# A two-layer conditioned transformer on eight cores: gelu in finer steps, a conditioning weight in halves, new orders of work

## The chip, the cores and the metric

The kernel runs on one Trainium2 chip with eight cores. Sixteen sequences of 256 tokens by 256 channels are split two to a core, and the cores exchange nothing. The metric is device time in microseconds, and the slowest of the eight cores sets it.

## The reference

Two transformer layers follow each other. Both take their scales and shifts from a conditioning vector of 256 numbers per sequence. Cut to what matters:

```python
# layer 0
tp = swiglu(cond @ w_t1 + b_t1) @ w_t2 + b_t2          # 256 -> 512 -> 256 -> 1024
shift1, scale1, shift2, scale2 = split(tp, 4)
h = rmsnorm(x, g1) * (1 + scale1) + shift1
x = x + mha(h)                                          # 16 heads of 16, rope, softmax
h = rmsnorm(x, g2) * (1 + scale2) + shift2
x = x + swiglu(h @ w_fc + b_fc) @ w_fo + b_fo           # 256 -> 2048 -> 1024 -> 256
# layer 1
mod = silu(cond) @ ada_w.T + ada_b                      # 1536: shift, scale, gate, twice
h = layernorm(x) * (1 + scale_a) + shift_a
x = x + gate_a * mha(h, padding mask)
h = layernorm(x) * (1 + scale_m) + shift_m
x = x + gate_m * (gelu_tanh(h @ fc1.T + b) @ fc2.T + b) # 256 -> 1024 -> 256
```

The first half of tp (shift1, scale1) is needed for the first attention, the second half (shift2, scale2) only for the first feed-forward.

## The kernel before, in words

Each engine follows an order written out by hand in the table ORDER (lines 62 to 170). An entry such as `b01.st.12` names a stream, a layer, a sequence, a kind of step and a number. Streams: a is the first half of attention (norm, qkv, rope, row maxima of the scores), b its second half (exponentials, values, projection), f a feed-forward, g the last feed-forward (layer 1, sequence 1), c the conditioning, w the splitting of the layer 0 feed-forward weight into two halves of 16 bits. Engines meet only through semaphores. An engine that waits for one holds up all that stands behind it in its own column.

**The start.** SyncE loads, in this order: the conditioning vector, the biases as columns (b_col), w_t1, the qkv bias, x of sequence 0, w_t2 (two row blocks of 512 KB), w_qkv (two of 384 KB), and then the rest. TensorE multiplies the vector by w_t1 (t1, L856), VectorE copies the result to rows (t1e), TensorE transposes it (t1t), VectorE adds the bias (t1b), ScalarE takes a tanh (t1tanh), VectorE forms the gated product (t1act). Then comes w_t2 (t2, 16 matmuls of 256 columns over both halves of tp), a copy (t2e), transposes (t2t), and on VectorE mods0, which makes the scales and shifts; mods0.0 are those of the attention, mods0.1 those of the feed-forward. x goes through squares (ScalarE, L485), stats (VectorE, L659), a power on GpSimd (L418), rstd (L682 to L685), norm (L693), transposes (turn_x, L913), and h (L495 and L730). Then qkv.0 to qkv.3 (L922). The larger conditioning product of layer 1 (ada, adae, adat, mods1, gates) follows between the attention's steps. Where TensorE would be idle, `warm` steps (L868) run a matmul of no use, 35 in all.

**The middle.** The scores of one sequence are reduced to maxima on VectorE (L803), the exponentials are on ScalarE (L539), in eight slots of probs. Two banks pX take the transposed scores, so st.n (L1009) waits for exponential n-2. GpSimd makes the low halves of the weight (wlo, L431), half or all of rope's sine products (sin, L458), and x plus bias (xb, L450), which the residual (res, L714) needs.

**The end.** For f10 and g11, TensorE makes 8 blocks of 128 hidden units. Before, a step fc.n makes blocks 2n and 2n+1 in one PSUM bank; two banks alternate. ScalarE adds the bias (xs, L561, two of 256 columns), squares (sq, L566), VectorE makes the argument (arg, L833), ScalarE a tanh (L570), VectorE the product (hid, L842), and fo.n (L1087) multiplies by the second weight. Buffers work and xs have two slots each. The residual res (L710, L714) of the two token tiles follows, and the output's DMAs.

Of the kernel before, what the change touches and what calls it, by code (L numbers as in the profile page):

```python
# [56 lines left out]
def scored(n):  # L57
# [6 lines left out]
        c00.warm.0 c00.t1.0 c00.warm.0 c00.t1t.0 c00.warm.0 c00.warm.0 c00.warm.0 c00.warm.0 c00.warm.0  # L64
        c00.warm.0 c00.warm.0 c00.t2.0 c00.warm.0 c00.warm.0 c00.warm.0 c00.t2t.0 a00.turn_x.0 a00.qkv.0
        a00.qkv.1 a00.qkv.2 a00.qkv.3 c00.ada.0 a00.turn.0 c00.warm.0 c00.warm.0 c00.warm.0 c00.warm.0
        c00.warm.0 c00.warm.0 c00.warm.0 a00.turn.1 a00.turn.2 a00.turn.3 a00.score.0 a00.score.1 c00.adat.0
        a00.score.2 a00.score.3 a00.score.4 c00.warm.0 c00.warm.0 c00.warm.0 c00.warm.0 a00.score.5
# [5 lines left out]
        b00.proj.0 b00.proj.1 a01.turn.0 c00.warm.0 c00.warm.0 c00.warm.0 c00.warm.0 c00.warm.0 c00.warm.0  # L74
        c00.warm.0 c00.warm.0 c00.warm.0 c00.warm.0 c00.warm.0 f00.turn_x.0 a01.turn.1 a01.turn.2 a01.turn.3
        f00.fc.0 a01.score.0 a01.score.1 a01.score.2 f00.fc.1 f00.fc.2 a01.score.3 a01.score.4 a01.score.5
        f00.fc.3 a01.turn.4 f00.fc.4 a01.score.6 a01.score.7 b01.st.0 b01.st.1 a01.score.8 f00.fc.5 f00.fc.6
        a01.score.9 b01.st.2 b01.st.3 a01.turn.5 f00.fc.7 a01.score.10 a01.score.11 b01.st.4 b01.st.5
# [1072 lines left out]
```

## Time and profile before

| | us |
|---|---|
| median of 3 runs (213.3 to 214.01) | 213.97 |
| the profiled execution | 213.93 |
| its span, slowest core (core 2) | 212.2 |
| spans of the cores | 209.2 to 212.2 |
| TensorE busy on core 2 | 186.3 (88%) |
| VectorE busy | 135.6 (64%) |
| ScalarE busy | 112.7 (53%) |
| GpSimd busy | 37.1 (18%) |

The span runs from the first to the last instruction of one core; the difference from the time of the execution, 1.7 us, lies around it. A core's granted clock is TensorE's: 1.0 is 2.4 GHz, and the other level is half of it. All times inside a trace count from the start of that core's span.

### The profile page before, as it was taken

The page shows a single profiled execution, that of the slowest core. Times are in us where ns is not written, and L with a number is a line of the kernel's source. Part 1 is how long each engine was busy: PE and PEld are TensorE (multiplying, and loading weights), DVE is VectorE, ACT ScalarE, POOL GpSimd, SP SyncE. Part 2 cuts the span into 40 slices and gives each one's busy share as a digit, 9 for nine tenths or more (in the row PEclk, how much of TensorE's full clock was granted, in tenths as well). Part 3 has the DMA queues.
Part 4 walks back from the last instruction along what each step waited for, and adds up shares of the span by engine and source line. Part 5 has one row for each costly group of instructions (what it writes and reads, how often), then busy time and mean ns, then how long its engine had stood idle before and what let it go on. Part 6 is the DMA issues. An engine that isn't in the chain of part 4 may idle for free.

```text
span 212.2 us, 3614 instructions; the slowest of 8 cores (209.2 to 212.2 us)
## 1 busy us (share of the span) xinstructions
PE 186.3 (88%) x1373; PEld 116.2 (55%) x1373; DVE 135.6 (64%) x341; ACT 112.7 (53%) x225; POOL 37.1 (18%) x40
## 2 busy tenths in 40 slices
...
DMA packets 7314, 13.15 MB, mean 62 GB/s; under 512 B 1272, under 2 KB 4860, under 8 KB 7298
## 3 DMA queue, kind: packets, MB, share of 16 engines
...
q14 instruction: 5, 0.04, 0.1%
...
## 4 chain that ended last, share of the span: by engine, by line
PE 64%; DVE 11%; ACT 11%; issue 5%; POOL 5%; DMA 3%; SPq 0%; ACTq 0%; DVEq 0%; POOLq 0%
PE pF L1079 10%; PE pF L942 10%; PE pS L922 8%; PE pV L1021 7%; PE pX L1009 5%; ACT probs L539 4%; PE pF L922 4%; DVE neg_max L803 3%; DMA probs<-in_t 3%; PE pS L994 3%; PE pT L922 2%; PE pS L981 2%; POOL w_fc_lo L431 2%; POOL rope_s L458 2%; PE pX L1087 2%
## 5 line engine op out<-in xcount | busy, mean ns | idle before, releaser
L539 ACT ACTIVATE probs<-pX 128x512 f32<-128x512 f32 x64 | 35.6, 601 | 15.5 <-PE pX L1009 15.2
L803 DVE TENSOR_REDUCE neg_max<-pS 128x2 f32<-128x512 f32 x44 | 29.4, 684 | 5.8 <-PE pS L994 5.1
L1079 PE MATMUL pF<-w_fo,hidden 128*128 128x256 f32 x96 | 22.2, 384 | 0.0
L1009 PE MATMUL pX<-qT,kT 64*128 64x256 f16 x128 | 19.5, 283 | 2.8 <-ACT probs L539 1.1
L1021 PE MATMUL pV<-probs,v_ones 128*32 128x256 f32 x256 | 18.5, 410 | 1.1 <-ACT probs L539 0.9
L1079 PEld LDWEIGHTS pF<-w_fo,hidden 128*128 128x128 f32 x96 | 17.8, 190 | 3.1 <-issue 0.8
L994 PE MATMUL pS<-kT,qT 64*128 64x256 f16 x88 | 16.0, 285 | 1.6 <-DVE neg_max L803 0.9
L922 PE MATMUL pS<-w_qkv,h_a 128*128 128x512 f32 x32 | 15.9, 618 | 0.0
L450 POOL TENSOR_TENSOR xb<-x,gate 128x512 f32<-128x512 f32 x4 | 5.1, 1268 | 56.7 <-DVE x L714 56.7
L1009 PEld LDWEIGHTS pX<-qT,kT 64*128 64x128 f16 x128 | 6.5, 95 | 13.6 <-ACT probs L539 6.9
L552 ACT ACTIVATE hidden<-pF,half_gate_b 128x256 f32<-128x256 f32 x16 | 7.6, 474 | 11.8 <-PE pF L942 11.6
L803 DVE TENSOR_REDUCE neg_max<-pT 128x2 f32<-128x512 f32 x20 | 13.6, 682 | 0.1
L942 PE MATMUL pF<-h_hi,w_fc_hi 128*128 128x256 f16 x64 | 12.4, 275 | 0.6 <-ACT h_f L495 0.4
L942 PE MATMUL pF<-h_lo,w_fc_hi 128*128 128x256 f16 x64 | 12.2, 273 | 0.1
L942 PE MATMUL pF<-h_hi,w_fc_lo 128*128 128x256 f16 x64 | 12.2, 273 | 0.0
L1021 PEld LDWEIGHTS pV<-probs,v_ones 128*32 128x32 f32 x256 | 6.9, 113 | 7.9 <-issue 3.3
L530 ACT ACTIVATE qT<-pT 128x512 f16<-128x512 f16 (+1 forms) x12 | 9.0, 746 | 4.2 <-PE pT L981 4.0
L868 PE MATMUL pF<-idle 128*128 128x512 f16 x35 | 10.2, 420 | 1.0 <-DVE idle L578 1.0
L418 POOL TENSOR_TENSOR rs_a<-rs_a,minus_half 128x2 f32<-128x2 f32 x5 | 3.5, 701 | 36.9 <-DVE rs_a L675 24.4
L495 ACT ACTIVATE h_a<-pS,mods 128x256 f32<-128x256 f32 x5 | 2.8, 563 | 12.5 <-PE pS L913 7.8
L922 PE MATMUL pT<-w_qkv,h_a 128*128 128x256 f32 x32 | 9.0, 405 | 0.0
L994 PEld LDWEIGHTS pS<-kT,qT 64*128 64x128 f16 x88 | 5.4, 96 | 6.6 <-DVE neg_max L803 3.3
...
## 6 DMA issues: line engine op xcount, KB each, us to landing
w_fc<-in_fc SPq DMA_DIRECT2D x4, 512.0 KB, 10.5
w_fo<-in_fo SPq DMA_DIRECT2D x2, 1024.0 KB, 13.2
w_qkv<-in_qkv SPq DMA_DIRECT2D x4, 384.0 KB, 10.4
hidden<-in_ada SPq DMA_DIRECT2D x1, 1536.0 KB, 14.5
...
x<-in_x SPq DMA_DIRECT2D x2, 256.0 KB, 9.9
```

Source lines behind the costliest of these rows:

```text
L450: pool.tensor_tensor(xb[s][:], src[:], over_tiles(bias), ALU.add).then_inc(sem(f"{stream}_xb"), 1)
L530: act.activation(dst, src, ACT.Copy).then_inc(sem(f"a_keep{n}"), 1)
L539: act.activation(probs[:, n % PRING].rearrange("p k t -> p (k t)"), pX[n % 2][:, :], ACT.Exp, scale=SCALE).then_inc(sem("b_exp"), 1)
L552: act.activation(work[stream][:, n % 2, 0:TOK], fc_bank[stream][n % 2][:, TOK:2 * TOK], ACT.Tanh, scale=0.5, bias=half_gate_b[:, n:n + 1]) ...
L803: dve.tensor_reduce(neg_max[:, t, 2 * p + e:2 * p + e + 3:2], tiles(use_bank(("score", n))[:, :]), AX.X, ALU.max, negate=True).then_inc(se ...
L868: pe.matmul(pF[1][:, :], idle[:], idle[:].unsqueeze(1).to_broadcast([P, 4, P]), start=True, stop=True)
L922: ins = pe.matmul(dst, l, r, start=(n == 0), stop=(n == len(pairs) - 1))
L942: ins = pe.matmul(dst, w[:, k, cols], moving[:, k], start=(first and k == 0), stop=(last and k == KT - 1))
L994: ins = pe.matmul(use_bank(("score", n))[:, i * TOK:(i + 1) * TOK], qT[s][rows, p + i, t * P:(t + 1) * P], kT[s][rows, p + i], start=True, ...
L1009: ins = pe.matmul(pX[n % 2][:, k * TOK:(k + 1) * TOK], kT[s][rows, n // 2, k * P:(k + 1) * P], qT[s][rows, n // 2], start=True, stop=True)
L1021: ins = pe.matmul(pV[32 * j:32 * j + 32, (n % 2) * TOK:(n % 2 + 1) * TOK], v_ones[s][:, k, h], probs[:, h % PRING, k], start=(k == 0), sto ...
L1079: ins = pe.matmul(pF[t][:, 0:D], hid["f"][:, k, t * P:(t + 1) * P], weights["fo", layer][:, k], start=(k == 0), stop=(k == HT - 1))
```

## The change

1. Last feed-forward (g11). Each block m of 128 hidden units gets its own bank, in turn pS[0], pS[1], pT; TensorE waits for the xs of block m-3. Steps of sq, arg, tanh and hid are five instead of four: three of two blocks, then two of one block. Their buffers are the two slots of g and the two of f. The order on ScalarE is xs, sq, xs, sq, tanh, ... instead of both xs ahead of both sq. xb of g11 waits until its normalised rows are made. res of f10 stands ahead of g11's arg steps on VectorE.
2. w_t2 is loaded and used in two column halves: the first half before w_qkv, the second behind it. t2, t2e and t2t have a step for each half, and t2.1 stands ahead of qkv.0 on TensorE. w_t1 is the first load, ahead of the conditioning vector and b_col.
3. New order tables. In the start, ScalarE does the squares ahead of the tanh of the conditioning, VectorE stats ahead of silu, t1b and t1act. adat goes from behind score.1 to behind turn.7, with four warm steps ahead of it; gates goes ahead of turn_x of a01; mods1 goes between the two norms. GpSimd does xb of b00 behind sin of a01, where it was ahead of wlo.2. There are 35 warm steps again, in other places. Other moves are by a step or two.

```diff
 "PE":
-        b00.st.11 a00.turn.7 b00.st.12 b00.st.13 b00.values.2 b00.st.14 b00.st.15 a01.turn_x.0 c00.gates.0
-        b00.values.3 a01.qkv.0 b00.heads.0 a01.qkv.1 b00.on_turn.0 a01.qkv.2 a01.qkv.3 b00.on_turn.1
+        c00.warm.0 c00.t1.0 c00.warm.0 c00.warm.0 c00.warm.0 c00.t1t.0 c00.warm.0 c00.warm.0 c00.warm.0
+        c00.warm.0 c00.warm.0 c00.t2.0 c00.t2t.0 a00.turn_x.0 c00.warm.0 c00.t2.1 a00.qkv.0 a00.qkv.1 a00.qkv.2
+        a00.qkv.3 c00.warm.0 c00.t2t.1 c00.warm.0 c00.warm.0 c00.warm.0 c00.warm.0 c00.ada.0 a00.turn.0
...
+        b00.st.11 a00.turn.7 c00.warm.0 c00.warm.0 c00.warm.0 c00.warm.0 c00.adat.0 b00.st.12 b00.st.13
+        b00.values.2 b00.st.14 b00.st.15 c00.gates.0 a01.turn_x.0 b00.values.3 a01.qkv.0 b00.heads.0
+        a01.qkv.1 a01.qkv.2 b00.on_turn.0 b00.on_turn.1 a01.qkv.3 b00.proj.0 b00.proj.1 c00.warm.0
...
 "DVE":
-        c00.silu.0 c00.wide.0 c00.t1e.0 c00.t1b.0 c00.t1act.0 a00.stats.0 a00.rstd.0 a00.norm.0 c00.t2e.0
-        a00.norm.1 c00.mods0.0 a00.h.1 a00.cos.0 c00.mods0.1 a00.sin.0 a00.cos.1 a00.sin.1 a00.qkr.0
+        c00.wide.0 c00.t1e.0 a00.stats.0 c00.silu.0 c00.t1b.0 c00.t1act.0 a00.rstd.0 a00.norm.0 c00.t2e.0
+        a00.norm.1 c00.mods0.0 a00.h.1 c00.t2e.1 a00.cos.0 a00.sin.0 a00.cos.1 a00.sin.1 a00.qkr.0
+        a00.rows.0 a00.qkr.1 c00.adae.0 a00.rows.1 c00.mods0.1 a00.keep.1 a00.keep.3 a00.smax.0 a00.smax.1
...
+        a00.slots.3 a01.stats.0 a01.rstd.0 a01.norm.0 c00.mods1.0 a01.norm.1 a01.h.1 c00.gates.0 b00.on.0
+        b00.on.1 a01.cos.0 a01.cos.1 a01.qkr.0 b00.res.0 b00.res.1 a01.rows.0 f00.stats.0 a01.qkr.1
...
+        f10.res.1 g11.arg.0 g11.arg.1 g11.hid.0 g11.arg.2 g11.hid.1 g11.arg.3 g11.hid.2 g11.arg.4 g11.hid.3
 "ACT":
-        c00.tanh.0 c00.t1tanh.0 a00.squares.0 a00.squares.1 a00.h.0 a00.qk.0 a00.qk.1 a00.v.0 a00.hi.0
+        a00.squares.0 a00.squares.1 c00.tanh.0 c00.t1tanh.0 a00.h.0 a00.qk.0 a00.qk.1 a00.v.0 a00.hi.0
...
+        b11.o.1 f10.tanh.2 f10.tanh.3 g11.h.0 g11.xs.0 g11.sq.0 g11.xs.1 g11.sq.1 g11.tanh.0 g11.xs.2
+        g11.sq.2 g11.tanh.1 g11.xs.3 g11.sq.3 g11.sq.4 g11.tanh.2 g11.tanh.3 g11.tanh.4
 "Pool":
-        c00.bias.0 a00.pow.0 a00.sin.0 a00.sin.1 w00.wlo.0 w00.wlo.1 a01.pow.0 b00.xb.0 w00.wlo.2 w00.wlo.3
-        a01.sin.0 a01.sin.1 b01.xb.0 f00.pow.0 f00.xb.0 b10.xb.0 a10.pow.0 f01.pow.0 f01.xb.0 b11.xb.0
+        c00.bias.0 a00.pow.0 a00.sin.0 a00.sin.1 w00.wlo.0 w00.wlo.1 a01.pow.0 w00.wlo.2 w00.wlo.3 a01.sin.0
+        a01.sin.1 b00.xb.0 b01.xb.0 f00.pow.0 f00.xb.0 b10.xb.0 a10.pow.0 f01.pow.0 f01.xb.0 b11.xb.0
@@
+        def g_bank(m):
+            return (pS[0], pS[1], pT)[m % 3][:, 0:TOK]
+        def g_piece(n):
+            if n < FC_STEPS[1] - 1:
+                cols, ms = slice(0, 2 * TOK), slice(2 * n, 2 * n + 2)
+            else:
+                m = n + FC_STEPS[1] - 1
+                cols, ms = slice((m % 2) * TOK, (m % 2 + 1) * TOK), slice(m, m + 1)
+            step = ms.start // 2
+            place = "g" if step < 2 else "f"
+            return work[place][:, step % 2, cols], xs[place][:, step % 2, cols], ms
@@
+            load(w_t1, a["t1"].rearrange("(k p) n -> p k n", p=P), "t1_in")
             load(cond[:], a["cond"].rearrange("(k p) s -> p k s", p=P), "cond_in")
             load(b_col[:], a["b_col"], "cols_in")
-            load(w_t1, a["t1"].rearrange("(k p) n -> p k n", p=P), "t1_in")
...
-                load(w_t2[k], a["t2"][k * P:(k + 1) * P, :], f"t2_{k}_in")
+                load(w_t2[k][:, 0:2 * D], a["t2"][k * P:(k + 1) * P, 0:2 * D], "t2_0_in")
             for k in range(KT):
                 load_rows("qkv", 0, k, 0, 3 * D)
+            for k in range(KT):
+                load(w_t2[k][:, 2 * D:4 * D], a["t2"][k * P:(k + 1) * P, 2 * D:4 * D], "t2_1_in")
@@
                 elif kind == "xb":
+                    if stream == "g":
+                        pool.wait_ge(sem("g_xn"), TT)
@@
                 elif kind == "t2":
-                    for k in range(KT):
-                        pe.wait_ge(sem(f"t2_{k}_in"), 16)
+                    pe.wait_ge(sem(f"t2_{n}_in"), 16 * KT)
                     pe.wait_ge(sem("t1_act"), 1)
-                    spread(pX[0], w_t2, act_wide, 2 * P, "t2_mm")
+                    after(pe, "t2_rows", n)
+                    spread(pX[0], [w[:, 2 * D * n:2 * D * (n + 1)] for w in w_t2], act_wide, P, "t2_mm")
@@
+                        if stream == "g":
+                            dst = g_bank(m[e])
+                            if m[e] == 2:
+                                pe.wait_ge(sem("a_max"), HEADS * 4)
+                            elif m[e] > 2:
+                                pe.wait_ge(sem("g_xs"), m[e] - 2)
@@
-                        for k in 2 * n, 2 * n + 1:
+                        for k in range(HT)[g_piece(n)[2]]:
```

## Rows read from the trace of the kernel before

**Rows 1.** The page: busy time, share, instructions; then the chain's shares by engine.
```profile
PE 186.3 (88%) x1373; PEld 116.2 (55%) x1373; DVE 135.6 (64%) x341; ACT 112.7 (53%) x225; POOL 37.1 (18%) x40
...
PE 64%; DVE 11%; ACT 11%; issue 5%; POOL 5%; DMA 3%; SPq 0%; ACTq 0%; DVEq 0%; POOLq 0%
```
**Rows 2.** Spans and mean granted TensorE clock of three cores.
```profile
core 2: 212.2 us, clock 0.984
...
core 5: 209.2 us, clock 1.000
...
core 7: 210.7 us, clock 0.990
```
**Rows 3.** The chain that ended last, its start: start us, us, what.
```profile
1.73 5.84 DMA probs<-in_t
7.70 1.08 PE pX L856 x16
...
15.80 0.57 ACT h_a L495
...
16.61 4.52 PE pS L922 x10
```
**Rows 4.** DMA issues on core 2: tile, count, KB each, us from issue to landing.
```profile
cond<-in_cond SPq DMA_DIRECT2D x1, 2.0 KB, 1.8
...
x<-in_x SPq DMA_DIRECT2D x1, 256.0 KB, 5.9
...
w_qkv<-in_qkv SPq DMA_DIRECT2D x1, 384.0 KB, 10.2
```
**Rows 5.** Timeline of SyncE's issues: start us, us, engine, line, operation, count.
```profile
2.88 0.40 SPq L345 DMA_DIRECT2D x<-in_x  x1
...
4.30 1.44 SPq L345 DMA_DIRECT2D w_qkv<-in_qkv  x2
```
**Rows 6.** Core 2 by windows: engines' busy us; clock, DMA share and GB/s come last.
```profile
3.00:4.00 1.00, 0.00 (x0) 0.00 (x0) 0.92 (x3) 0.00 (x0) 1.00 (x2) 1.00 1.07 25
```
**Rows 7.** Timeline of core 2, squares, t1act and stats in the start.
```profile
10.14 0.40 ACT L485 ACTIVATE xn_a<-x 128x256 f32<-128x256 f32 x1
...
10.67 0.22 DVE L619 TENSOR_TENSOR act_wide<-t_act,t 128x64 f32<-128x64 f32 x1
...
11.07 0.17 DVE L659 TENSOR_SCALAR rs_a<-sums_a 128x2 f32<-128x2 f32 x1 [0.17 <-ACT xn_a L485]
```
**Rows 8.** Timeline of core 2: warm steps, adat, st.12 behind turn.7, wlo.2.
```profile
26.66 1.67 PE L868 MATMUL pF<-idle 128*128 128x512 f16 x7
...
31.38 0.55 PE L862 MATMUL pF<-id,cond_rows 128*128 128x128 f32 x3
...
46.83 0.87 PE L1009 MATMUL pX<-qT,kT 64*128 64x256 f16 x4 [0.74 <-ACT qT L530]
...
51.62 4.21 POOL L431 TENSOR_TENSOR w_fc_lo<-w_fc,w_fc_hi 128x1024 f16<-128x1024 f32 x2 [5.08 <-ACT w_fc_hi L476]
```
**Rows 9.** Timeline of core 2: GpSimd's xb and pow, and VectorE beside them.
```profile
45.35 1.21 DVE L682 TENSOR_TENSOR rs_a<-rs_a 128x2 f32<-128x2 f32 x1 [0.81 <-POOL rs_a L418]
...
59.93 1.26 POOL L450 TENSOR_TENSOR xb<-x,b_row 128x512 f32<-128x512 f32 x1
60.49 0.42 DVE L714 SCALAR_TENSOR_TENSOR x<-pX,xb 128x256 f32<-128x256 f32 x1 [1.12 <-PE pX L922]
...
62.62 1.07 POOL L418 TENSOR_TENSOR rs_f<-rs_f,minus_half 128x2 f32<-128x2 f32 x1 [1.42 <-DVE rs_f L659]
```
**Rows 10.** Waits of TensorE between 68 and 194 us: us in total, times, longest.
```profile
PE pV L1021 <- ACT probs L539: 0.9, 1, 0.9
```
**Rows 11.** Timeline of core 2, the end.
```profile
193.87 7.14 PE L922 MATMUL pS<-h_a,w_fc 128*128 128x256 f32 x32 [0.73 <-DVE h_a L730]
...
205.42 3.72 PE L1087 MATMUL pX<-w_fo,probs 128*128 128x256 f32 x16 [0.57 <-DVE probs L842]
...
208.31 0.42 DVE L710 SCALAR_TENSOR_TENSOR x<-pX,gate 128x256 f32<-128x256 f32 x1 [0.76 <-PE pX L1087]
...
209.64 0.42 DVE L714 SCALAR_TENSOR_TENSOR x<-x,xb 128x256 f32<-128x256 f32 x1
```

More of the change, by code:

```diff
@@ L63 @@
     "PE": """
[L64 to L68, printed above, removed]
@@ L74 @@
[L74 to L78, printed above, removed]
@@ new lines @@
+        a01.turn.0 c00.warm.0 c00.warm.0 c00.warm.0 c00.warm.0 c00.warm.0 c00.warm.0 c00.warm.0 c00.warm.0
+        f00.turn_x.0 a01.turn.1 a01.turn.2 a01.turn.3 f00.fc.0 a01.score.0 a01.score.1 a01.score.2 f00.fc.1
+        f00.fc.2 a01.score.3 a01.score.4 a01.score.5 f00.fc.3 a01.turn.4 f00.fc.4 b01.st.0 b01.st.1
+        a01.score.6 a01.score.7 f00.fc.5 f00.fc.6 b01.st.2 b01.st.3 a01.score.8 a01.score.9 a01.turn.5
+        f00.fc.7 a01.score.10 a01.score.11 b01.st.4 b01.st.5 b01.values.0 a01.score.12 a01.score.13 b01.st.6
@@ new lines @@
+        b01.st.7 f00.fo.0 a01.turn.6 f00.fo.1 b01.st.8 b01.st.9 a01.score.14 a01.score.15 b01.values.1
+        b01.st.10 b01.st.11 f00.fo.2 a01.turn.7 f00.fo.3 b01.st.12 b01.st.13 b01.values.2 b01.st.14
+        b01.st.15 b01.values.3 a10.turn_x.0 b01.heads.0 a10.qkv.0 b01.on_turn.0 a10.qkv.1 b01.on_turn.1
+        b01.proj.0 b01.proj.1 a10.qkv.2 a10.qkv.3 a10.turn.0 a10.turn.1 a10.turn.2 a10.turn.3 f01.turn_x.0
+        a10.score.0 a10.score.1 f01.fc.0 f01.fc.1 a10.score.2 a10.score.3 a10.score.4 f01.fc.2 f01.fc.3
@@ L106 @@
-        b00.on.1 a01.cos.1 a01.qkr.0 b00.res.0 b00.res.1 a01.rows.0 f00.stats.0 a01.qkr.1 f00.rstd.0
-        f00.norm.0 f00.norm.1 a01.rows.1 f00.h.1 f00.hlo.0 a01.keep.1 a01.keep.3 a01.smax.0 f00.silu.0
-        f00.hid.0 a01.smax.1 a01.smax.2 f00.silu.1 f00.hid.1 a01.smax.3 f00.silu.2 a01.slots.0 f00.hid.2
-        a01.smax.4 a01.smax.5 f00.silu.3 f00.hid.3 a01.smax.6 f00.silu.4 f00.hid.4 a01.smax.7 a01.slots.1
-        f00.silu.5 f00.hid.5 a01.smax.8 f00.silu.6 a01.smax.9 f00.hid.6 a01.smax.10 a01.smax.11 a01.slots.2
@@ L111 @@
-        f00.silu.7 f00.hid.7 a01.smax.12 a01.smax.13 a01.smax.14 a01.smax.15 a01.slots.3 f00.res.0 f00.res.1
-        a10.stats.0 a10.rstd.0 a10.norm.0 a10.norm.1 a10.h.1 b01.on.0 b01.on.1 a10.rows.0 b01.res.0
-        b01.res.1 f01.stats.0 a10.rows.1 f01.rstd.0 f01.norm.0 f01.norm.1 a10.keep.1 f01.h.1 f01.hlo.0
-        a10.keep.3 a10.smax.0 a10.smax.1 f01.silu.0 f01.hid.0 a10.smax.2 f01.silu.1 f01.hid.1 a10.smax.3
-        a10.slots.0 f01.silu.2 f01.hid.2 a10.smax.4 f01.silu.3 a10.smax.5 f01.hid.3 a10.smax.6 f01.silu.4
```

173 lines of the change are left out of this document (105 added, 68 removed).

## The prediction

> **What bounds the kernel now.** I read the page first. TensorE is busy for 88% of the span and carries 64% of the chain that ended last [rows 1]. So most of this kernel gains nothing from a faster ScalarE or VectorE; it gains where TensorE stands idle, and that is in the start, in the first exponentials, and a little in the end. Then the cores: core 2 sets the time with 212.2 us, core 5 needs 209.2 [rows 2]. Both run the same program. The reader is to see the clock beside it: 0.984 against 1.000, so part of the gap is TensorE at the lower of its two levels.
>
> Third, the chain in order of time, its start [rows 3]. It waits for the first large weight, which lands at 1.73 + 5.84 = 7.57; t1 runs at 7.70, h is made at 15.80, and qkv.0 begins at 16.61. Fourth, the timelines of three places: the start, 45 to 63 us and the end. They give the terms below.
>
> **The start.** *Loads.* The second w_qkv block is issued at about 5.02 (the second of the pair that starts at 4.30) and lands 10.2 later, at 15.2 [rows 4, 5]. The same bytes stand ahead of the second half of w_t2 in the new order as stood ahead of this block, the block itself now included. So t2.1's weight lands at 15.2 too, less what the new first places save. The vector lands 1.8 us after its issue at 0.74 [rows 4], so data can flow from about 2.3. But between 3 and 4 us the DMA engines are full (share 1.07) with 25 GB/s: small packets, the columns of b_col, ahead of w_t1 [rows 6]. With w_t1 first, about a microsecond that was only latency or issue is used for 512 KB, and the small packets still have to be moved behind it. I take 0.8 us for everything from x on. Bounds: 0, if the small packets cost as much as before and no gap was there, and 1.0, which is the distance by which w_t1's issue moves (1.73 to 0.74).
>
> *The conditioning chain.* It now hangs on x. x landed at 2.88 + 5.9 = 8.8 [rows 4, 5], now at 8.0. The squares take 0.93 us to stats (10.14 to 11.07) [rows 7]. Behind stats VectorE does silu (about 0.5 with its wait for the tanh), then t1b, the tanh and t1act; by the rows of before that last piece ends at 10.89 and starts at 9.83, 1.06 long. So act_wide is made at 8.0 + 0.93 + 0.5 + 1.1 = 10.5, against 10.89. w_t1's own earlier landing (near 5 us) is thus wasted: t1, t1e are early, t1b stands in VectorE's queue behind stats. t2.0 has half the columns, and the price of t1, 1.08 [rows 3], ends at 11.7; the copy, transposes, mods0 and h took 15.80 + 0.57 - 14.24 = 2.1 behind the last t2 matmul, so h is ready at 13.8.
>
> *What is late next.* qkv.0 does not start then: t2.1 stands ahead of it on TensorE and waits for its weight, at 15.2 - 0.8 = 14.4, plus 0.1, plus 1.08 of matmuls. qkv.0 starts at 15.6 instead of 16.61: gain 1.0 on core 2. With no earlier landing the start is 16.4, gain 0.2; the other end is 1.2. On the other cores qkv.0 started earlier (about 15.6) with almost the same landings, so they gain about 0.0 to 0.8. As the slowest core counts, and core 2 need not be it again, I take 0.8.
>
> *What goes between.* adae and mods0.1 move on VectorE to places where it waits anyway for ScalarE's copies; the warm steps, t2t.1 and ada ahead of turn.0 take 0.25 + 0.4 + 1.0 + 1.5 = 3.1 us, against 2.46 from the end of qkv to turn.0 before. This makes turn.0 0.6 late, hidden by ScalarE, which splits a weight until about 28.8 and only then takes turn.0's bank. If that cover were gone it would cost up to 0.6. Taking adat (0.55) from behind score.1 saves TensorE time where VectorE's maxima are the bound: nothing, at most 0.5.
>
> **Behind turn.7.** Before, TensorE waits 0.74 us ahead of st.12 for a copy [rows 8]. Now four warm steps and adat fill the gap. Seven warm steps took 1.67, so four take about 0.9; adat took 0.55, of which 0.48 before the next instruction [rows 8]. That is 1.4 in a gap of 0.74: st.12 is 0.6 late. Behind it are values.2, st.14 and st.15, for these exponential 14, for that h of a01 and the split of the weight on ScalarE, and then wlo.2, with which GpSimd's unbroken run from 51.62 begins [rows 8]. ScalarE already stands idle for 0.72 ahead of exponential 14, so nothing absorbs the delay: cost 0.6. Bounds 0 (the copy is late by as much) and 0.7.
>
> **xb of b00.** Before, it is free: it runs at 45.28 while GpSimd has nothing else. Now it stands behind sin of a01. GpSimd runs without a gap from wlo.2 to 59.93, where b01's xb starts [rows 9]. In that place b00's xb now takes 1.26, and b00's residual, which started at 60.49 [rows 9], starts at 61.25; res.1 then ends 0.35 later. So stats, and pow, which was at 62.62 [rows 9], move by 0.45 at least. b01's xb then runs from 61.2 to 62.5, right beside rows.0 of a01 on VectorE, which reads two tiles. In this kernel such pairs stretch: the tiny L682, 0.16 us elsewhere, took 1.21 beside an xb [rows 9]. So rows.0 waits until 62.5 and the whole is 0.8. I take 0.8; bounds 0.3 and 1.3. What was won in return, L682 of a01 no longer stretched, ends in TensorE's wait: turn_x comes behind st.15 in any case.
>
> The Trainium skill, in "SBUF — State Buffer", section "SBUF: two separate sides", says that VectorE's instructions with two SBUF inputs and GpSimd's that read SBUF take a shared pair of ports as an exclusive lock, and the loser waits for the whole instruction. It speaks against this move. By that rule the term is the 0.8; with ports that only shared bandwidth it would be nearer 0.45 and the sum 0.35 lower.
>
> **Middle.** From 68 to 194 us TensorE is nearly always busy. Only small waits can be moved, the largest but one 0.9 us (values on the last exponentials) [rows 10], and in front of that one the order is the same in both tables. I take a gain of 0.2 for all the small moves; bounds are that wait on either side, -0.9 to +0.9.
>
> **The end.** fc.n and fo.n of g11 are 7.14 and twice 3.72 us of matmuls from 193.87 [rows 11]. One behind the other they end at 208.45; now they end at 209.14, with 0.57 idle before the last two fo. The finer steps allow this: by durations of before, the last xs is done at 202.2, the two last tanh by 204.4 and 205.4, ahead of fo.3 (206.6) and fo.4 (207.5). TensorE becomes the bound, gain 0.69 there. But the residuals follow: VectorE starts at 208.31 on tile 0, and four instructions end at 210.06, without a gap [rows 11]. In the new order tile 0 is ready one block, 0.47, ahead of the end of fo.4, not two; so it starts at 208.1 and ends at 209.85. Gain 0.2, bounds 0 (one hid late) and 0.7. The later xb of g11 makes VectorE's rstd 1 us quicker, but turn_x waits for f10's fo until 192.5, and nothing is won; f10's residual moved forward fills idle time, since arg.0 isn't due before 197.
>
> **Sum.** On the profiled execution: 213.93 - 0.8 + 0.6 + 0.8 - 0.2 - 0.2 = 214.1. The clock may move either way, below; a small allowance for fewer idle stretches, 0.2, gives 213.9. The profiled execution lies 0.04 from the median of the runs, so this is the forecast: no change.
>
> **Rivals.**
> *The clock rises (faster).* The new table fills the idle time before st.12. Core 7's clock fell at 46 us, right behind the waits of that stretch; core 5's didn't. Core 7 starts qkv.0 only 0.14 later and ends 1.5 later [rows 2], so one fall costs about 1.3. Core 2 has two. If the slowest core has one fall less and the landings gain their full 1.0: 213.9 - 1.3 - 0.2 = 212.4. For it: four warm steps at the place. Against: the waits of 43 to 45 us are before that place and stay.
>
> *The clock falls (slower).* The same number of warm steps is spread elsewhere. TensorE now waits idle for t2.1's weight from 13.2 to 14.4, and between turn.0 and turn.1 there are two warm steps for seven, about 1.2 us less. If one more fall comes on the slowest core: 213.9 + 1.3 = 215.2. It decides from one more fall among those of the slowest core. For it: core 2 already fell at 39 us and at 165, other cores at only one of these, so falls come close to chance. Against: five of the warm steps only moved ahead of turn.0.
>
> *The second half isn't in the way (faster).* If neither st.12 nor xb cost anything, as their cover is larger than on core 2, the sum is 213.9 - 1.4 = 212.5. Against: the gap before st.12 is 0.74 on each core that I looked at.
>
> *It doesn't do what it says.* The finer gelu gives back nothing at all as the residuals start at the same time: 214.1.
>
> **How the numbers follow.** A measurement of this kernel tells about 0.5%, 1.07 us, from no change, so same is 212.9 to 215.0. Chances: forecast, with the last rival in it, 0.42; clock rises 0.20; cover larger 0.14; clock falls 0.24. Faster 0.34, same 0.42, slower 0.24. The forecast's own range is 213.0 to 215.0. The range for 8 in 10 reaches to both sides' cases: 211.9 to 215.6.
>
> **What would show it.** qkv.0 at 15.6 on core 2 and at 14.6 to 15.6 elsewhere, with TensorE's last wait ahead of it for the DMA of w_t2. t1b behind stats. st.12 without a wait, 1.4 us behind turn.7. Two xb in a row near 60 us and residuals that wait for GpSimd. fc and fo of g11 without a gap, and the last residual 0.2 nearer to them. I am wrong if qkv.0 starts before 14.5, if st.12 still waits for ScalarE, if pow of f00 keeps its distance of 11 us from wlo.2, or if a span changes by what the clock column explains and nothing else does.

## The result, and the profile after

The change made the kernel slower: 216.17 us median of four runs (215.36 to 216.93) for 213.63 (213.26 to 214.01). The ratio is 1.0135, interval 1.0097 to 1.0172, so about 2.9 us where I forecast none; the time lies above my range (211.9 to 215.6). The profiled execution took 216.24 us. Medians here are of all runs, while ratios and the mean spans below leave out the slow ones, in which one die was over 1% longer than the other at a lower clock or the time was over 1.5% above the kernel's fastest.

Two of the eight cores of the kernel after, by span and mean granted clock of TensorE (for before, [rows 2]):

```profile
core 4: 214.1 us, clock 0.966
...
core 6: 212.9 us, clock 0.999
```

Seven cores (all but core 1, 210.5) are now slower than the 210.7 of core 7 before, so this is no single unlucky core. Core 6 is the riddle: 212.9 us with a clock column that says 0.999. The page of core 4, total busy times and then the slices:

```profile
PE 188.9 (88%) x1389; PEld 118.2 (55%) x1389; DVE 132.7 (62%) x344; ACT 113.9 (53%) x227; POOL 37.5 (18%) x40
...
PEclk9955998899999999999999999999999999999999
```

PE is busy 2.6 us more than in [rows 1], with only 16 matmuls more. The third and fourth slice of PEclk (10.7 to 21.4 us) say 5, half speed, and the seventh and eighth say 8. The chain, as in [rows 3]:

```profile
6.95 8.41 DMA rope_s<-in_t
16.48 7.02 PE pS L973 x10
...
62.55 2.46 POOL xb L471 x2
```

The tiles rope_c and rope_s hold the two row blocks of w_t2, so a wait for "rope_s<-in_t" is one for w_t2; which of its column halves is meant, the time tells. The second half is issued at 6.95 and lands at 15.36. Then the ten qkv matmuls take 7.02 us, for 4.52 in [rows 3]: the same work, 2.5 us more. TensorE's timeline of the stretch, core 4 (start us, us, engine, line, tiles, shapes, count, idle before and its releaser):

```profile
11.76 0.65 PE L906 MATMUL pX<-rope_c,act_wide 128*32 128x128 f32 x8 [2.70 <-DMA rope_s<-in_t]
...
13.51 1.06 PE L964 MATMUL pS<-id,xn_a 128*128 128x128 f32 x4
14.36 0.63 PE L918 MATMUL pF<-idle 128*128 128x512 f16 x1
15.40 0.65 PE L906 MATMUL pX<-rope_c,act_wide 128*32 128x128 f32 x8 [0.41 <-DMA rope_s<-in_t]
...
16.95 3.78 PE L973 MATMUL pS<-w_qkv,h_a 128*128 128x512 f32 x4
...
21.20 2.30 PE L973 MATMUL pS<-w_qkv,h_a 128*128 128x512 f32 x4
```

And windows of the same core (busy us of each engine; clock, DMA share, GB/s last):

```profile
16.00:18.00 2.00, 2.00 (x15) 0.66 (x8) 0.29 (x1) 0.00 (x0) 0.00 (x0) 0.50 0.99 325
...
22.00:24.00 2.00, 2.00 (x7) 0.81 (x6) 1.02 (x2) 0.46 (x1) 0.74 (x1) 1.00 0.99 346
```

On this core the clock is at 2.4 GHz from 8.2 us, falls to 1.2 GHz at 11.6 and is back at 2.4 GHz at 21.9, and from 16 us on TensorE is busy without a break. The fall begins at the end of the 2.70 us in which TensorE stood idle ahead of t2.0 (9.06 to 11.76), long before the 0.41 us ahead of t2.1. Four wide matmuls take 3.78 us; on a core at the full clock they take 1.98 (below). The transposes at 13.51 take 1.06 where the kernel before took 0.60. Core 6 solves its riddle: a row of its timeline and one of its windows.

```profile
16.93 3.78 PE L973 MATMUL pS<-w_qkv,h_a 128*128 128x512 f32 x4
```

```profile
16.00:18.00 2.00, 2.00 (x15) 0.66 (x6) 0.29 (x1) 0.00 (x0) 0.00 (x0) 1.00 0.95 277
```

Its matmuls are as slow as core 4's, but the column says 1.00. The first clock record of this core comes at 21.5 us; ahead of it the column has nothing to show and prints full speed. So the durations must be read, not the column, until the first record. On cores 2, 6 and 7 TensorE had never reached 2.4 GHz by then; on cores 0, 1, 3, 4 and 5 it had (records at 7.8 to 9.5 us) and fell again at 11.4 to 14.6 us. Ahead of t2.0 the eight cores stood idle for 0.9 to 2.7 us, ahead of t2.1 for 0.2 to 2.5. On cores 0, 3, 4 and 5 the fall begins before the wait ahead of t2.1 does, on core 1 only behind that wait, 2.49 us long.

Milestones of both profiled executions, means over the eight cores, put the loss in place. "smax.0" is the first maximum of a00:

```
                      before   after   difference
qkv.0 starts           15.69   16.16      +0.5
turn.0 starts          25.28   27.86      +2.6
smax.0 starts          30.56   33.10      +2.5
w00.wlo.2 starts       49.82   52.61      +2.8
f00.pow starts         61.08   64.44      +3.4
last instruction      210.18  212.79      +2.6
```

The start loses 2.6, the stretch up to wlo.2 0.2, the stretch of xb 0.6, and what lies behind it gives 0.7 back. These are two single executions: four other profiled kernels that keep the start of before (late_only, xb_only, gelu_only, adat_only) have qkv.0 at 15.9 to 16.2 and turn.0 at 25.5 to 25.8 in the mean, so a few tenths of a step in the start are not told from chance here.

### The profile page after: what moved, and what is told of

Same layout as the page of the kernel before. It is cut to its first block, busy times and chain, and to the rows that moved or that the text cites. A ratio compares the mean times of both kernels' runs of the same rounds, so it can differ in the third digit from the quotient of the medians.

```text
span 214.1 us, 3653 instructions; the slowest of 8 cores (210.5 to 214.1 us)
## 1 busy us (share of the span) xinstructions
PE 188.9 (88%) x1389; PEld 118.2 (55%) x1389; DVE 132.7 (62%) x344; ACT 113.9 (53%) x227; POOL 37.5 (18%) x40
## 4 chain that ended last, share of the span: by engine, by line
PE 65%; DVE 13%; ACT 5%; POOL 5%; DMA 4%; issue 4%; SPq 3%; ACTq 0%; DVEq 0%; POOLq 0%
PE pF L1140 10%; PE pS L973 10%; PE pF L993 10%; PE pV L1072 6%; DVE neg_max L842 5%; PE pX L1060 4%; DMA rope_s<-in_t 4%; PE pF L973 3%; PE pT L973 3%; PE pX L1148 3%; PE pS L1032 3%; SPq L362 3%; PE pS L1045 2%; POOL w_fc_lo L450 2%; ACT probs L560 2%
## 5 line engine op out<-in xcount | busy, mean ns | idle before, releaser
L1060 PE MATMUL pX<-qT,kT 64*128 64x256 f16 x128 | 18.3, 273 | 1.2 <-ACT probs L560 0.5
L1072 PE MATMUL pV<-probs,v_ones 128*32 128x256 f32 x256 | 17.1, 385 | 1.0 <-ACT probs L560 0.9
L973 PE MATMUL pS<-w_qkv,h_a 128*128 128x512 f32 x32 | 18.0, 689 | 0.0
L1045 PE MATMUL pS<-kT,qT 64*128 64x256 f16 x88 | 14.8, 277 | 2.0 <-DVE neg_max L842 1.2
L918 PE MATMUL pF<-idle 128*128 128x512 f16 x35 | 11.8, 449 | 1.0 <-DVE idle L617 1.0
L973 PEld LDWEIGHTS pS<-w_qkv,h_a 128*128 128x128 f32 x32 | 6.1, 213 | 6.7 <-issue 6.7
## 6 DMA issues: line engine op xcount, KB each, us to landing
w_fo<-in_fo SPq DMA_DIRECT2D x2, 1024.0 KB, 13.2
```

Source lines behind the costliest of these rows:

```text
L918: pe.matmul(pF[1][:, :], idle[:], idle[:].unsqueeze(1).to_broadcast([P, 4, P]), start=True, stop=True)
L973: ins = pe.matmul(dst, l, r, start=(n == 0), stop=(n == len(pairs) - 1))
L1045: ins = pe.matmul(use_bank(("score", n))[:, i * TOK:(i + 1) * TOK], qT[s][rows, p + i, t * P:(t + 1) * P], kT[s][rows, p + i], start=True, ...
L1060: ins = pe.matmul(pX[n % 2][:, k * TOK:(k + 1) * TOK], kT[s][rows, n // 2, k * P:(k + 1) * P], qT[s][rows, n // 2], start=True, stop=True)
L1072: ins = pe.matmul(pV[32 * j:32 * j + 32, (n % 2) * TOK:(n % 2 + 1) * TOK], v_ones[s][:, k, h], probs[:, h % PRING, k], start=(k == 0), sto ...
```

## The experiments

In what follows "mean span" is the mean over all eight cores of the runs that are compared. The time itself goes by the slowest core, where chance counts for more; the mean span tells tenths apart. The kernel before has 210.2 to 210.5 in the sets of runs. "At the full clock" is a core whose mean clock is 0.997 or more.

**start_only.** The kernel before, with the whole start of the change:

```diff
-            load(w_t1, ...)            # third load
+            load(w_t1, ...)            # first load
-                load(w_t2[k], ..., f"t2_{k}_in")
+                load(w_t2[k][:, 0:2 * D], ..., "t2_0_in")
...
+                load(w_t2[k][:, 2 * D:4 * D], ..., "t2_1_in")
-  c00.t2.0 c00.warm.0 c00.warm.0 c00.warm.0 c00.t2t.0 a00.turn_x.0 a00.qkv.0
+  c00.t2.0 c00.t2t.0 a00.turn_x.0 c00.warm.0 c00.t2.1 a00.qkv.0
```

> The kernel before with the start of the changed one (w_t1 first, w_t2 in halves, its order of steps and warm steps up to score.1), and all else as before. Theory (the start costs all of the loss, through a late second half of w_t2 and a TensorE at its lower clock in qkv): turn.0 near 27.9 us against 25.3 before, time 2.4 to 3.0 us above before. Rival (the loss comes from the middle, xb and adat): 0 to 0.5 above before.

Measured: 216.87 us, ratio 1.0142 (1.0081 to 1.0202), mean span +2.8. turn.0 starts at 26.7 to 30.0 us, and every core shows a fall of the clock that begins between 11.8 and 15.2 us. The start alone costs as much as the whole change.

**warm_places.** Warm steps in the places of the change (five ahead of t2.0, where the change has four), loads and weight as before:

```diff
-  c00.t2.0 c00.warm.0 c00.warm.0 c00.warm.0 c00.t2t.0 a00.turn_x.0 a00.qkv.0
+  c00.t2.0 c00.t2t.0 a00.turn_x.0 c00.warm.0 a00.qkv.0
```

> The kernel before, only with the warm steps of the start in the places of the changed one: 1, 3, 5, none behind t2, one ahead of qkv.0, five ahead of ada and two ahead of turn.1. Theory (the places of the warm steps decide the clock in qkv): the ten matmuls of qkv 0 and 1 take about 7 us instead of 4.5 on most cores, time 1.5 to 3 us above before. Rival (the gap that the late weight leaves on TensorE decides it): qkv at full clock, time within 0.5 of before.

Measured: 214.14 us, ratio 1.0011 (0.9979 to 1.0044). No core falls in the start, and turn.0 stays 9.6 us behind qkv.0. TensorE's idle time ahead of t2.0 is 0 to 0.85 us here, for 0.9 to 2.7 in the change. So the new places of the warm steps do nothing by themselves; they do it together with the new loads and the waits that these bring ahead of t2.0 and t2.1.

**after_warm12.** The kernel after, with its idle stretches in the start filled:

```diff
+  8 x c00.warm.0
   c00.t2.0 c00.t2t.0 a00.turn_x.0 c00.warm.0
+  4 x c00.warm.0
   c00.t2.1 a00.qkv.0
```

> The changed kernel with 12 more warm steps: 8 ahead of t2.0 and 4 ahead of t2.1, where TensorE waits for data. Theory (the clock costs about 2 us): qkv at full clock, time 1.5 to 2.5 below the changed kernel, so 0 to 1 above before. Rival (the loss is in loads and order, the clock is only its companion): no change against the changed kernel, 2.5 above before.

Measured: 214.64 us, ratio 1.0016 (0.9982 to 1.005), mean span +0.2. TensorE's timeline, core 4:

```profile
14.76 0.42 PE L904 MATMUL pX<-rope_c,act_wide 128*32 128x128 f32 x8 [0.65 <-DMA rope_s<-in_t]
...
15.65 1.98 PE L971 MATMUL pS<-w_qkv,h_a 128*128 128x512 f32 x4
...
22.25 0.38 PE L916 MATMUL pF<-idle 128*128 128x512 f16 x1
22.47 0.27 PE L910 MATMUL pX<-id,cond_rows 128*128 128x128 f32 x1
22.58 1.03 PE L916 MATMUL pF<-idle 128*128 128x512 f16 x4
23.54 1.50 PE L904 MATMUL pF<-hidden,silu_wide 128*32 128x384 f32 x16
24.96 0.62 PE L1030 MATMUL pS<-id,k_rows 128*128 128x128 f16 x8
```

1.98 for 3.78, and turn.0 starts at 24.6 to 25.9 us (mean 25.30, before 25.28). TensorE does more work, useless work, and the kernel is some 2 us faster (1.5 by the medians, 2.5 by the ratios). No core falls in the start. The clock was the loss of the start; without it the start is even with before, within the few tenths said above. Four of the ten runs took 216 us or more, and the ratio leaves them out. The profiled one is among them (218.15): its core 2 falls at 31.7 us, for 13.7.

**after_warm8.** Only the eight ahead of t2.0; one warm step is left ahead of t2.1.

```diff
+  8 x c00.warm.0
   c00.t2.0 c00.t2t.0 a00.turn_x.0 c00.warm.0 c00.t2.1
```

> The changed kernel with only the 8 warm steps ahead of t2.0. Theory A (TensorE must be brought to its high level before t2.0, by a long unbroken run, and then the 1 us gap ahead of t2.1 does no harm): qkv 0 and 1 at full clock on most cores, time as with 12 warm steps, about 0.5 above before. Theory B (the gap ahead of t2.1, 0.8 to 2.5 us, lets the clock fall by itself): qkv at half clock on most cores, time 2 above before.

Measured: 216.38 us, ratio 1.0074 (1.0033 to 1.0115), mean span +0.7. Four cores (0, 3, 4, 7) fall at 14.9 to 16.7 us and start turn.0 at 26.5 to 27.4; the other four keep the clock there and start it at 24.7 to 25.1. Core 0:

```profile
12.82 0.38 PE L915 MATMUL pF<-idle 128*128 128x512 f16 x1
14.97 0.43 PE L903 MATMUL pX<-rope_c,act_wide 128*32 128x128 f32 x8 [1.77 <-DMA rope_s<-in_t]
```

So the wait ahead of t2.1 is enough by itself for a fall on half of the cores. The four that fell had waited 1.51 to 2.00 us there (1.77 on this one), the four that kept the clock 0.37 to 1.16. By the medians that costs the time about as much as the whole change (216.38, with 213.95 for before in the same set), by the ratio about half. The profiled execution, 214.56, is one of the three fastest of ten, and its slowest core is none of the four but core 1, which fell later, at 30.4 us.

**late_only.** The kernel before, with the finer gelu and the new tables from f00 on:

```diff
-  ... PE from a01.turn.0, DVE from f00.stats.0, ACT from f00.squares.0: tables of before
+  ... tables of after
-                    if n >= 2:
+                    if n >= 2 and stream == "f":
```

> The kernel before with only the late parts of the change: the last gelu in finer steps and the order tables from f00 on. Theory (the distance from the first turn of f00 to the end is 0.55 us shorter in the trace of after): 0.5 below before. Rival (that difference is the clock's): same as before.

Measured: 213.20 us, ratio 0.9984 (0.9957 to 1.0011), mean span -0.5. The late half of the change is a small gain.

**warm12_xb_back.** after_warm12, with b00.xb again ahead of w00.wlo.2:

```diff
-  w00.wlo.2 w00.wlo.3 a01.sin.0 a01.sin.1 b00.xb.0 b01.xb.0
+  b00.xb.0 w00.wlo.2 w00.wlo.3 a01.sin.0 a01.sin.1 b01.xb.0
```

> The changed kernel with 12 more warm steps and b00's xb back ahead of wlo.2. Theory (xb costs 0.8 us behind sin, on the path): from wlo.2 to pow of f00 11.0 us instead of 11.83, time 0.8 below the kernel with 12 warm steps, 0.3 to 0.5 below before. Rival (the stage has slack behind it): the distance shrinks and the time stays within 0.3 of the kernel with 12 warm steps.

Measured: ratio 1.0021 (0.9978 to 1.0063), mean span -0.9, median of all twelve runs 215.59; the ratio goes by six of them. By the slowest core nothing is to be seen. By the cores it is: wlo.2 to pow of f00 is 11.0 us on each core, and was 11.8 in after_warm12; and cores at the full clock need 209.2 us, where those of after_warm12 need 210.1. In the profiled run core 1 fell to half speed at 28.6 us, for 17 us, and set the time (217.52); in four other runs some core had a mean clock of 0.958 to 0.960.

**xb_only.** The kernel before, with this one move of the change:

```diff
-  b00.xb.0 w00.wlo.2 w00.wlo.3 a01.sin.0 a01.sin.1 b01.xb.0
+  w00.wlo.2 w00.wlo.3 a01.sin.0 a01.sin.1 b00.xb.0 b01.xb.0
```

> The kernel before, only with b00's xb behind sin of a01 on GpSimd. Theory: pow of f00 0.8 us later after wlo.2 (11.8 instead of 11.0), time 0.8 above before. By bandwidth sharing alone 0.45. Rival (hidden): 0.

Measured: 214.45 us, ratio 1.0012 (0.9977 to 1.0048), mean span +0.6. GpSimd on core 2:

```profile
58.01 2.48 POOL L447 TENSOR_TENSOR xb<-x,b_row 128x512 f32<-128x512 f32 x2
61.27 1.07 POOL L415 TENSOR_TENSOR rs_f<-rs_f,minus_half 128x2 f32<-128x2 f32 x1 [0.78 <-DVE rs_f L656]
```

Its wlo.2 starts at 49.68, so pow comes 11.59 behind it, for 11.00 in [rows 8, 9]; on six of the cores the distance is 11.57 to 11.59. That is 0.59, between the 0.8 and the 0.45 that I had expected by my two theories. The move costs 0.6 on the mean span here and 0.9 by the cores at the full clock of the pair above, less than the slowest core's time can tell.

**t21_behind_qkv0.** after_warm8, xb back, and t2.1 one step later:

```diff
-  a00.turn_x.0 c00.warm.0 c00.t2.1 a00.qkv.0 a00.qkv.1
+  a00.turn_x.0 c00.warm.0 a00.qkv.0 c00.t2.1 a00.qkv.1
```

> As the changed kernel, with 8 warm steps ahead of t2.0, xb back, and t2.1 behind qkv.0 instead of ahead of it. Theory (qkv.0 waits only for the late second half, h is ready at 13.2 to 14.2): qkv.0 starts at 14.2 to 15, turn.0 0.5 to 1.0 earlier than in the kernel before, time 0.8 to 1.3 below before. Rival (w_qkv's landing or the clock takes the place of that wait): qkv.0 not before 15.3, time within 0.5 of before.

Measured: 213.14 us, ratio 0.9951 (0.9907 to 0.9994), mean span -1.5. Core 4:

```profile
14.63 0.37 PE L970 MATMUL pS<-bias,sel 64*128 64x512 f16 x1 [0.71 <-ACT h_a L513]
14.93 1.98 PE L970 MATMUL pS<-w_qkv,h_a 128*128 128x512 f32 x4
16.84 0.43 PE L903 MATMUL pX<-rope_c,act_wide 128*32 128x128 f32 x8
```

TensorE waits for the second half no more: t2.1 runs without idle time ahead of it, and the transposes of its result lie behind qkv. This is what splitting the weight can give: qkv.0 starts at 14.6 (mean) for 15.7, and turn.0 at 24.8 for 25.3, or for the 25.5 to 25.8 of the other kernels that keep the start of before. Of the 1.5 us on the mean span, late_only had 0.5.

**gelu_only.** Of the late half only g11: its banks, its steps and its own order; the middle as before.

```diff
-  ... PE from g11.turn_x.0, DVE from g11.stats.0, ACT from g11.h.0: tables of before
+  ... tables of after
```

> The kernel before with the finer gelu of the last sequence (g11) alone: its banks, its steps, xb of g11 behind the norm, and the order of g11's own steps; every table up to g11 is that of before. late_only, which had this and the moved steps from f00 on, took 0.5 us off the mean of the cores' spans (209.9 for 210.4). Theory (the prediction's end): TensorE runs fc and fo without a gap, but the residuals follow it, so 0.2 us are won and 0.2 come from the moves in the middle: mean of the spans down by 0.2 against the kernel before, ratio 0.999. Rival, by the trace after the change (15.3 us from the first fc of g11 to the last residual, for 16.2 before): the end alone wins 0.5 to 0.8 us and the moves in the middle nothing or a small loss: mean of the spans down by 0.5 or more, ratio 0.996 to 0.998.

Measured: 213.10 us, ratio 0.9965 (0.9947 to 0.9982), mean span -0.8. The rival's number, not my step's. The finer gelu is worth 0.8, and the middle of the change costs 0.3 (late_only had -0.5). From pow of f00 to the last instruction it is 148.0 us on each core here, and in the changed kernel and on five cores of late_only 148.3 to 148.5. The middle is not only moved steps: it has three warm steps fewer behind a01.turn.0.

**adat_only.** The kernel before, with adat moved:

```diff
-  a00.score.1 c00.adat.0 a00.score.2
+  a00.score.1 a00.score.2
-  a00.turn.7 b00.st.12
+  a00.turn.7 c00.warm.0 c00.warm.0 c00.warm.0 c00.warm.0 c00.adat.0 b00.st.12
```

> The kernel before with one thing changed: adat moved from behind score.1 to just ahead of st.12, with four more warm steps ahead of it. Theory A (the prediction's step): TensorE starts st.12 0.6 us later, nothing behind it absorbs that, so smax.0 to wlo.2 grows from 18.9 to 19.5 us on cores without a fall of the clock, and the mean of the cores' spans by 0.6: ratio 1.002 to 1.003. Theory B (from the trace after the change): st.12 starts 0.4 to 0.6 later but st.13 waits for exponential 11, which stands behind keep.7 on ScalarE, so values.2 keeps its time: smax.0 to wlo.2 stays at 18.9, mean of the spans unchanged within 0.1, ratio 1.000.

Measured: 215.26 us, ratio 1.006 (1.0036 to 1.0084), mean span +0.9. Both theories missed. On the cores without a fall in that stretch (6 and 7) smax.0 to wlo.2 is 18.87 and 18.88 us, as theory B said: the delay of st.12 costs nothing. But six of eight cores fall at 32 to 39 us; before, one did. (The three cores that fell at 45 to 46 us before no longer do.) TensorE behind score.1, first the kernel before and then this one, core 0 of each:

```profile
30.20 0.55 PE L862 MATMUL pF<-id,cond_rows 128*128 128x128 f32 x3
30.68 0.74 PE L994 MATMUL pS<-kT,qT 64*128 64x256 f16 x4
31.63 0.39 PE L994 MATMUL pT<-kT,qT 64*128 64x256 f16 x2 [0.21 <-DVE neg_max L803]
```

```profile
30.59 0.38 PE L992 MATMUL pS<-kT,qT 64*128 64x256 f16 x2
31.53 0.39 PE L992 MATMUL pS<-kT,qT 64*128 64x256 f16 x2 [0.57 <-DVE neg_max L801]
32.13 0.39 PE L992 MATMUL pT<-kT,qT 64*128 64x256 f16 x2 [0.21 <-DVE neg_max L801]
```

Adat stood in TensorE's wait for VectorE's maxima. Taken out, it leaves 0.57 us idle. The four new warm steps come much later, at 46 us, so they have no part in a fall at 32. The windows of this core show what follows:

```profile
30.00:32.00 2.00, 0.98 (x8) 0.37 (x8) 1.73 (x4) 1.17 (x2) 1.15 (x2) 1.00 1.02 332
32.00:34.00 2.00, 1.87 (x8) 0.55 (x8) 1.93 (x6) 0.00 (x0) 1.37 (x1) 0.77 0.62 228
34.00:36.00 2.00, 1.80 (x11) 0.63 (x9) 1.16 (x3) 0.60 (x1) 0.00 (x0) 0.50 0.23 86
```

**more_warm_turn1.** t21_behind_qkv0, six warm steps between turn.0 and turn.1 for two.

```diff
-  a00.turn.0 c00.warm.0 c00.warm.0 a00.turn.1
+  a00.turn.0 6 x c00.warm.0 a00.turn.1
```

> t21_behind_qkv0 with six warm steps between turn.0 and turn.1 where it had two. In that kernel some cores lost the full clock at about 29 us, where TensorE waits for ScalarE behind turn.0. If these falls come from that idle stretch, they go, the four steps (0.9 us) lie in TensorE's waiting time and cost nothing, and the median is 212.3 to 213.0 with a ratio of 0.992 to 0.995. If they don't come from there, the falls stay and the time is that of t21_behind_qkv0, 213.1, or up to 0.5 more where the four steps stand in front of turn.1.

Measured: ratio 0.9926 (0.9895 to 0.9956), mean span -1.7, but the median of all twelve runs is 213.96: in six of them some core had a mean clock of 0.968 or less, and the ratio goes by the other six. In the profiled run (214.83) cores 3 and 6 fell at 30.2 and 32.2 us. The falls did not go, so they don't come from this idle stretch alone.

**adat_mid_back.** more_warm_turn1, with adat again behind score.1, and the middle's order as before:

```diff
-  a00.score.1 a00.score.2
+  a00.score.1 c00.adat.0 a00.score.2
-  ... PE from a01.turn.0, DVE from f00.stats.0, ACT from f00.squares.0, up to g11: tables of after
+  ... tables of before
```

> more_warm_turn1 with two further things put back as the kernel before has them: adat behind score.1, and the order of the steps from f00 up to g11. What is left of the change is the split second weight (t2.1 behind qkv.0) and the finer gelu of g11, and there are more warm steps in the start. If adat ahead of st.12 is what made the clock fall at 32 to 39 us (six of eight cores in adat_only), these falls go, and fewer than half of the runs have a core with a fall of more than 3.4 us ahead of 60 us; if they come from the split start itself, they stay. Middle: gelu_only is 0.25 us under late_only on the mean of the cores' spans (209.66 against 210.44 before; late_only 209.89 against 210.39), so the moved steps of the middle cost 0.3 and giving them back wins 0.3: mean of the spans on cores at the full clock 208.1 instead of 208.4, median 211.7 (211.3 to 212.3), ratio 0.990 (0.988 to 0.993). If the moved steps in the middle cost nothing, it stays at 208.4 and 212.0.

Measured: 211.91 us median of 13 runs, for 213.47; ratio 0.9922 (0.9887 to 0.9957), mean span -1.8. No core of the profiled run falls between 19 and 160 us (core 2 falls at 15.3), and in one run of 13 was a core's mean clock under 0.98. Cores at the full clock need 207.8 us, 2.0 less than the 209.8 of before in the same set; in more_warm_turn1 it was 1.6 less. The moved steps of the middle start behind 59 us, so the falls near 30 us went with adat's return. The kernel is faster than before. By the ratio it is no faster than more_warm_turn1, but there the ratio leaves six of twelve runs out, and here one of thirteen. One of its cores at the full clock:

```profile
core 0: 207.5 us, clock 1.000
```

## Why the prediction was wrong, step by step

The forecast sum had terms of the right kind in the late half and missed what made the result.

*The step that failed: the clock, -0.2 in the sum, measured +2.6.* My sum gave the clock "a small allowance for fewer idle stretches, 0.2", to the good. Measured is a loss of 2.6 us by turn.0, the difference of the changed kernel and after_warm12 (27.86 and 25.30): 0.5 ahead of qkv.0 and 2.1 in qkv and behind it. I wrote that "TensorE now waits idle for t2.1's weight" and listed the wait under the rival of a falling clock, at one fall on the slowest core, +1.3, chance 0.24. The rival's mechanism was right; its reach and its price weren't. The waits stand ahead of the densest stretch of the start, so half speed is not chance on one core but there on all eight, and it lengthens matmuls that lie on the path: 7.02 for 4.52. start_only, after_warm12 and after_warm8 show it. I priced a fall from core 7, which had fallen at 46 us, against core 5, which had not [rows 2]; there TensorE is only partly the bound. The price of a fall is that of the stretch in which it lies. The Trainium skill, in "TensorE: Matmul & The Clock Gate", section "Part 1: The HAM clock gate (the "warmup" mystery)", calls half rate the level of a cold engine; the trace agrees with its 3.78 for 1.98 on core 6, which had no record of full speed before 21.5.

I also saw only one of the two waits. t2.0 has an idle stretch ahead of it as well, of 0.9 to 2.7 us, and on four of the five cores that had reached 2.4 GHz the fall begins at its end or behind it, before the wait ahead of t2.1. It has two sources. The early w_t1 lets t1 and the warm steps behind it run 2.0 us earlier in the mean (t1 at 4.7 to 5.6 us, before at 6.8 to 7.7), while t2.0 comes only 1.2 earlier (9.9 to 11.8, before 11.5 to 13.2), with four warm steps directly ahead of it instead of seven. And I had t2.0 start when act_wide is made. On cores 0, 2, 4, 5 and 6 it waited for the first half of w_t2, which came up to 1.7 us behind act_wide (core 5: 9.51 and 11.20).

*Start, -0.8: measured 0.* In after_warm12, where the clock is out of it, qkv.0 starts at 15.67 in the mean, for 15.69 before, and for 15.9 to 16.2 in the other kernels with the start of before; so it is 0 to 0.5. On the mean span after_warm12 is 0.2 above before, with 0.6 of that xb's and -0.5 the late half's, which leaves about 0.1 for the start. w_t1 landed early (issued at 0.74, t1 at 4.7 to 5.6), but the small packets were moved behind it. Windows of core 4 after, to be held against [rows 6]:

```profile
4.00:5.00 1.00, 0.00 (x0) 0.00 (x0) 0.00 (x0) 0.00 (x0) 0.65 (x1) 1.00 0.78 140
5.00:6.00 1.00, 0.65 (x13) 0.59 (x16) 0.20 (x1) 0.00 (x0) 0.00 (x0) 1.00 0.65 62
6.00:7.00 1.00, 1.00 (x12) 0.28 (x3) 0.29 (x1) 0.00 (x0) 0.81 (x1) 1.00 0.62 116
```

They take their time in front of x, for which ScalarE waits until 9.17 on this core and until 6.5 on the earliest. Still x landed at 7.7 in the mean for 8.5, about my 0.8. What bounds qkv.0 is the second half of w_t2, and there the step failed. With the same bytes ahead of it I had it land where w_qkv's second block had, less 0.8. That block landed at 14.5 in the mean before, and the second half of w_t2 lands at 15.1 (14.3 to 16.0): 0.6 later instead of 0.8 earlier. So the gain of x doesn't reach qkv.0. And SyncE issues four transfers for w_t2 where it had two:

```profile
5.25 1.66 SPq L362 DMA_DIRECT2D rope_c<-in_t  x1
6.95 0.71 SPq L362 DMA_DIRECT2D rope_s<-in_t  x1
```

The transfer for which qkv.0 waits is issued as late as 6.95 (5.8 to 7.2 on the eight cores), behind one whose issue alone takes 1.66; w_qkv's second block was issued at 4.8 to 5.2. Whether that makes it land late no run here shows. That the chain hangs on x came true on cores 1, 3 and 7 alone, and t1's early weight was worse than wasted, as said above. t2.1's weight as the last wait ahead of qkv.0 came true on each core.

*turn.0, +0.6 but hidden: measured 0.* In after_warm12 the steps between qkv and turn.0 start at 22.25, 22.47, 22.58, 23.54 and 24.96: 2.7 us, not the 3.1 of added durations. The rows overlap; distances from start to start are what adds up. turn.0 stands 9.6 us behind qkv.0 as before.

*Behind turn.7, +0.6: measured 0.* TensorE and ScalarE on core 6 after:

```profile
46.85 1.03 PE L918 MATMUL pF<-idle 128*128 128x512 f16 x4
47.06 0.64 ACT L551 ACTIVATE qT<-pT 128x512 f16<-128x512 f16 x1
47.55 0.65 ACT L560 ACTIVATE probs<-pX 128x512 f32<-128x512 f32 x1
47.72 0.49 PE L912 MATMUL pF<-id,cond_rows 128*128 128x128 f32 x3
...
48.14 0.50 PE L1060 MATMUL pX<-qT,kT 64*128 64x256 f16 x4
```

st.12 starts 1.52 behind turn.7 (46.62), for the 1.4 that I wrote. But behind it is st.13, and that waits anyway for the bank that exponential 11 empties (47.55), which ScalarE does behind keep.7 (47.06). st.12 and st.13 now run together in 0.50; before, they took 0.87 [rows 8]. smax.0 to wlo.2 is 18.9 us in both kernels where no fall lies in it. I had followed the one step behind the delay and not asked for what the next step waits.

*Adat's old place, "nothing, at most 0.5": a loss.* I looked at what it took from the path and not at what it gave as cover. Alone it costs 1.3 us by the ratio of 1.006, 0.9 on the mean span.

*xb, +0.8: measured 0.8 in the changed kernel, 0.6 alone.* wlo.2 to pow is 11.8 us for 11.0, and the two xb take 2.46 in a row; on the mean span it is 0.6 to 0.9. But the 0.8 was met partly by luck. xb_only has 0.59; the other 0.24 come from GpSimd, which reaches its first xb 8.56 us behind wlo.2 in the changed kernel and 8.31 before, a delay that is covered as long as only one xb follows (warm12_xb_back has the 8.56 too, and 11.0 to pow). I had 0.35 for rows.0's wait beside b01's xb; it is 0.3:

```profile
62.52 2.50 POOL L471 TENSOR_TENSOR xb<-x,b_row 128x512 f32<-128x512 f32 x2
...
64.58 0.71 DVE L825 TENSOR_TENSOR q_rows<-rope_c,q_rows 128x256 f16<-128x256 f32 x1
```

The first half of rows.0 takes 0.71 on this core (core 4), for the 0.40 that it took at 61.72 on core 2 before, and ends 0.27 behind the second xb. With that wait, and with the 1.21 of the tiny L682 beside an xb [rows 9], the trace agrees with the exclusive lock that the Trainium skill tells of ("SBUF — State Buffer", section "SBUF: two separate sides"). The size of the whole term doesn't decide for it: xb_only's 0.59 lies between 0.8 and 0.45.

*Middle -0.2: measured +0.3. End -0.2: measured -0.8.* The middle is the difference of late_only and gelu_only; which of its moves costs, or whether its three warm steps fewer do, is open. The end of core 4 after, for [rows 11]:

```profile
196.64 1.97 PE L973 MATMUL pS<-h_a,w_fc 128*128 128x256 f32 x8 [0.73 <-DVE h_a L769]
...
203.62 7.07 PE L1148 MATMUL pX<-w_fo,probs 128*128 128x256 f32 x32
...
210.30 0.42 DVE L749 SCALAR_TENSOR_TENSOR x<-pX,gate 128x256 f32<-128x256 f32 x1 [2.54 <-PE pX L1148]
...
211.55 0.43 DVE L753 SCALAR_TENSOR_TENSOR x<-x,xb 128x256 f32<-128x256 f32 x1
```

From the first fc to the last residual it is 15.34 us, before 16.19. TensorE runs without a gap and the first residual starts 0.39 ahead of its end, for the 0.35 that I wrote. But I had the matmuls end 14.58 us behind the first fc, from added durations (7.14 and twice 3.72), and they end at 14.05: again pieces overlap, 7.07 for the two halves. So TensorE ends 1.22 earlier, where I had 0.69, and the residuals give back 0.37 of it, where I had 0.49.

*The sum with what was measured.* The parts are means over the cores and are to be held against means. In the two profiled executions they are +2.6 up to turn.0 (start 0, clock 2.6), +0.2 up to wlo.2, +0.6 up to pow of f00 (0.8 from xb, but cores 3, 4 and 7 of the kernel before, those that fell at 45 us, needed 11.6 to 11.8 there already) and -0.7 behind it (middle +0.3, end -0.8, and chance): +2.6 in all. Over all runs the mean span is 2.0 above that of before, as far as sets of runs taken apart can tell, and the ratio of the slowest cores is worth 2.9. The parts one by one give more: start +2.8, adat +0.9, xb +0.6, late half -0.5, together +3.8. They don't add. In the changed kernel the stretch in which adat_only loses is only 0.25 longer than before, for 1.3 in adat_only, and why is open: the change has a warm step between score.2 and score.3 that adat_only hasn't, and still four of its cores fall at 35 us.
